# Norm and transpose of the attention inputs moved into the attention's plan, pair by pair

**Profile.** The page is one execution under the profiler, slowest core; times in us unless marked ns, Lnnn a source line. Parts: engine busy times, 40 slices in busy tenths (PEclk is TensorE's granted clock), DMA queues, the critical chain, the costliest instruction groups (busy, mean ns, idle before and its releaser), DMA issues.

```text
span 2480.7 us, 44508 instructions
## 1 busy us (share of the span) xinstructions
PE 2233.5 (90%) x15310; PEld 1720.0 (69%) x15310; DVE 1244.6 (50%) x3538; ACT 1048.0 (42%) x2819; POOL 299.3 (12%) x347
## 2 busy tenths in 40 slices
PE   4999998999968899689999999999879859999998
PEld 3777777677746667477777777777657547777765
DVE  5778874222243522544445444454542267777713
ACT  2777773222223223134444444444312137777811
POOL 0000001111142254000000000000034300000020
PEclk9999999999979899889999999999979969999999
DMA  6888876222245322310000000000232268888600
GB/s 190 204 200 194 203 186 242 86 85 85 67 137 181 121 68 65 85 41 14 11 8 17 11 16 8 11 17 1 93 125 65 78 180 204 198 198 199 145 12 22
DMA packets 149432, 252.52 MB, mean 102 GB/s; under 512 B 14736, under 2 KB 124640, under 8 KB 146544
## 3 DMA queue, kind: packets, MB, share of 16 engines
q1 hardware_dynamic: 138560, 220.31, 32.9%
q0 software_dynamic: 10656, 29.37, 3.7%
HBM read 191.04 MB, written 58.59 MB: 101 GB/s over the span
## 4 chain that ended last, share of the span: by engine, by line
PE 77%; DVE 12%; issue 4%; DMA 4%; ACT 2%; SPq 1%; DVEq 0%; POOL 0%; ACTq 0%; POOLq 0%
PE bank L1687 8%; PE bank L940 8%; PE bank L971 6%; PE bank L1720 6%; PE bank L859 5%; PE bank L855 5%; PE bank L1752 5%; PE bank L885 4%; PE bank L928 4%; PE bank L870 3%; PE bank L846 3%; PE bank L1737 3%; PE bank L923 3%; PE bank L2045 2%; PE bank L2031 2%
## 5 line engine op out<-in xcount | busy, mean ns | idle before, releaser
L940 PE MATMUL bank<-ident,arena 112*125 112x112 f32 x2352 | 371.5, 275 | 3.3 <-DVE arena L1195 0.3
L940 PEld LDWEIGHTS bank<-ident,arena 112*125 112x125 f32 x2352 | 337.3, 188 | 46.4 <-issue 12.0
L1222 ACT ACTIVATE arena<-arena,mx 112x375 f32<-112x375 f32 x512 | 308.6, 604 | 118.5 <-DVE mx L1174 117.9
L1174 DVE CUSTOM_DVE_ANT_0 arena<-bank,maskf 112x375 f32<-112x375 f32 x512 | 273.8, 543 | 81.5 <-PE bank L923 79.4
L923 PE MATMUL bank<-kS,qS 128*112 128x376 f32 x512 | 235.8, 461 | 48.4 <-DMA kS<-key_halves 24.2
L1186 DVE TENSOR_REDUCE mx<-bank 112x1 f32<-112x375 f32 x256 | 128.9, 543 | 240.0 <-PE bank L928 240.0
L1687 PE MATMUL bank<-arena 128*128 x532 | 229.5, 554 | 2.6 <-issue 1.5
L1195 DVE COPY arena<-bank 125x336 f32<-125x336 f32 x448 | 214.6, 503 | 33.5 <-PE bank L940 33.5
L1222 ACT ACTIVATE arena<-bank,mx 112x375 f32<-112x375 f32 x272 | 156.0, 575 | 171.3 <-DVE mx L1186 150.0
L971 PE MATMUL bank<-arena 125*32 125x112 f32 (+1 forms) x4608 | 202.0, 264 | 2.9 <-DVE arena L1195 2.9
L971 PEld LDWEIGHTS bank<-arena 125*32 125x32 f32 (+1 forms) x4608 | 143.7, 118 | 85.6 <-issue 67.9
(11 more groups left out here) (243 smaller groups left out, 3409.9 us busy)
## 6 DMA issues: line engine op xcount, KB each, us to landing
kS<-key_halves SPq DMA_DIRECT2D x256, 188.0 KB, 5.5
qS<-query_halves SPq DMA_DIRECT2D x128, 224.0 KB, 4.5
arena<-in_ctxT SPq DMA_DIRECT2D x64, 376.0 KB, 4.7
key_halves<-arena SPq DMA_DIRECT2D x64, 376.0 KB, 5.1
arena<-in_f_out SPq DMA_DIRECT2D x21, 768.0 KB, 4.6
query_halves<-arena SPq DMA_DIRECT2D x32, 448.0 KB, 3.9
arena<-in_f_up SPq DMA_DIRECT2D x4, 2816.0 KB
arena<-results SPq DMA_DIRECT2D x20, 448.0 KB, 7.7
```

The source lines that it names most:

```text
L940: m = pe.transpose(bank[2 + g % 2][0:KT, k * S:(k + 1) * S], pr[:, g % t.NR, k * KT:(k + 1) * KT], ident[0:S, 0:S])
L1174: dve.tensor_tensor_reduce(sm[:, g % 2, :], bank[g % 2][0:S, 0:SK], maskf[:, :], 1.0, 3e38, ALU.add, ALU.min, mx[:, g % t.NR:g % t.NR + 1])\
L1222: act.activation(pr[:, g % t.NR, :], src, ACT.Exp, bias=mx[:, g % t.NR:g % t.NR + 1], scale=-1.0, accum_out=row_sum(t, b)[:, h:h + 1]).the ...
```

**Timings so far.**

| what | us |
|---|---|
| median of three runs | 2485.0 |
| the profiled execution's own time | 2482.4 |
| its span in the trace | 2480.7 |
| PE busy in the span | 2233.5 |
| first scores of layer 0 start | 49.7 |
| last product of the experts of layer 0 ends, first queries of layer 1 start | 699.1, 725.6 |
| last product of layer 1 ends, first keys of layer 2 start | 1029.2, 1073.9 |
| last product of layer 2 ends, first keys, first scores of layer 3 start | 1972.2, 2011.8, 2029.0 |
| PE, DVE busy in 50 us of layer 0's attention (100 to 150) | 47.0, 40.8 |
| PE, DVE busy in 50 us of layer 2's attention (1300 to 1350) | 49.7, 23.0 |
| granted clock in 700 to 750, 1050 to 1100, 2000 to 2050 | 0.73, 0.79, 0.73 |

**Reference program.**

```python
def ln(x): return (x - mean(x)) / sqrt(var(x) + 1e-5)
for L in range(4):
    x = x + attention[L](ln(x), ctx, ctx)     # heads: 16x16, 1x256, 16x64, 16x16; L0 and L3 masked
    h = ln(x)
    if L < 3:
        x = x + experts[L](h)   # 8 experts, top 1, 2 and 2; L0 and L1 also have a shared gated part
    else:
        x = layernorm(x + mlp(h)) * gamma + beta
```

**Modification.** The norm stage is gone. Its work is a step of the plan: for each pair of batches, reading back and adding the expert results ("in" steps on VectorE), statistics, a root on GpSimd, the normed rows, and a transposing product "x" on TensorE. The first pairs of layers 1 and 2 are done in the tail of the shared part of the experts before, where layer 2's weights and first context are also split. The halves of queries and keys are made from PSUM, the upper on ScalarE and the lower on VectorE, and queries lie in DRAM without the doubling by parity. Biases are added to x by GpSimd. Contexts of layer 1 are asked for ahead of the barrier. x is loaded in pairs and part of the first loads is issued on ScalarE's queue.

```diff
-        def ln_stats(dve, k, of): ...
-        def ln_vector(dve, k): ...
-        def ln_scalar(act, k): ...
-        def ln_tensor(pe, k): ...
+        def row_in(dve, t, pair, i):
+            ...
+            if i < 2 * K:
+                if i == 0:
+                    dve.wait_ge(rows_landed[pair], t.back0 + 16 * K)
+                src = inb(t, pair, k)[:, i % 2, :]
+                if t.L == 1:
+                    ins = dve.tensor_tensor(xb(b), src, xb(b), ALU.add)
+                else:
+                    g = t1[k] if t.L == 2 else t1[4 + k]
+                    ins = dve.scalar_tensor_tensor(out=xb(b), in0=src, scalar=g[:, b:b + 1], in1=xb(b),
+                                                   op0=ALU.mult, op1=ALU.add)
+            elif i < 2 * K + 2:
+                ins = dve.bn_stats(stats[:, b, :], xb(b))
+            elif i < 2 * K + 4:
+                ins = dve.bn_aggr(mv[:, b, :], stats[:, b, :])
+            elif i == 2 * K + 4:
+                ins = dve.tensor_scalar(newton_in[:, pair % 2, :], mv[:, two, 1], EPS, None, ALU.add)
+            elif i == 2 * K + 5:
+                dve.wait_ge(ln.in_rooted, t.L * (B // 2) + pair + 1)
+                ins = dve.scalar_tensor_tensor(out=nmr[:, two], in0=mv[:, two, 0], scalar=-1.0, ...)
+            else:
+                for bb in range(2):
+                    ins = dve.tensor_scalar(inb(t, pair)[:, bb, :], xb(b), rstd[:, b:b + 1], nmr[:, b:b + 1], ...)
+                ins.then_inc(ln.in_xn, 1)
...
 def steps(self):
-            ahead = [s for s, _, _ in a + c]
+            if self.halves:
+                self.before = [("ctx", 0)] + first + last
+                ahead = [("wh", 0), ("ctx", 0)] + k + [("wh", 1)] + v + first + last + [turn] + q
+            elif self.L == 0:
+                ahead = k[:1] + first + last + [turn] + k[1:] + [lower[1], ("mask",), lower[2]] + q + [lower[0]] + v
+            else:
+                ahead = [("mask",)] + k + lower[1:] + v + first + last + [turn] + q + [lower[0]]
+            for pair in range(1, B // 2):
+                first, last, turn = self.norm_in(pair)
+                at = max(0, 2 * pair - 3) * H
+                for step in first:
+                    extras[at].append(step)
+                    at += 1
+                extras[at + 1].append(last[0])
+                extras[at + 2].append(last[1])
+                extras[at + 4].append(turn)
...
-            ahead = [gen("q", 0, o) for o in range(self.NO)]
+            self.before = normed[0][0] + normed[1][0] + normed[0][1] + normed[1][1]
+            ahead = self.before + [normed[0][2], normed[1][2]]
+            ahead += [gen("q", 0, o) for o in range(self.NO)] + normed[2][0]
+            ahead += [("shift", 0, i) for i in range(SHIFT_STEPS)]
...
 att_vector
-                dve.tensor_copy(a[:, 1].bitcast(F32R), a[:, 0]).then_inc(t.split, 1)
-                dve.wait_ge(t.split, at + 1)
-                dve.tensor_tensor(a[:, 2].bitcast(F32R), a[:, 0], a[:, 1], ALU.subtract).then_inc(t.split, 1)
+                    ins = dve.tensor_tensor(keys[:, 1, part - 1, 0:SK].bitcast(F32R), src[:, 0:SK],
+                                            keys[:, 0, part - 1, 0:SK], ALU.subtract)
 att_scalar
+                    ins = act.activation(keys[:, 0, part - 1, 0:SK].bitcast(F32R), src[:, 0:SK], ACT.Copy)
...
 moe_vector
-            collect(dve, f)
+                    if s >= f.tail.start:
+                        next_rows(s - f.tail.start)
+                next_rows(len(f.tail))
...
 sync
             moe_sync(sp, ffn[0])
+            scattered(sp, ffn[0])
+            first_contexts(sp, att[1])
+            sp.wait_ge(stage_done, 3 * 2)
+            sp.dma_start(wR[:, :, :], A["f1_r"]).then_inc(loaded["r1"], 16)
+            later_contexts(sp, att[1])
             sp.wait_ge(stage_done, 3 * 3)
-            sp.dma_start(wR[:, :, :], A["f1_r"]).then_inc(loaded["r1"], 16)
-            both_contexts(sp, att[1])
...
             for L in range(4):
-                ln_tensor(pe, 2 * L)
-                finish(pe, 3 * L)
                 att_tensor(pe, att[L])
-                finish(pe, 3 * L + 1)
+                finish(pe, 2 * L)
                 ffn_tensor(pe, ffn[L])
```

More of the change, by code:

```diff
@@ L95 @@
 PLACE = {
[L96 to L100, removed]
+    0: dict(up=WF_AT + SLOT1 - 22528, out=[TAB_AT], shared=WF_AT + SLOT1, hot=10240),
+    1: dict(up=WF_AT, out=[V_AT], shared=WF_AT + 6144, hot=10240),
+    2: dict(up=WF_AT, out=[10240, 14336], b1=W2A_AT + 2048, b2=W2A_AT, hot=18432),
 }
@@ L136, in __init__ @@
         self.moe = L < 3
+        self.KI = FFN[L - 1]["K"] if L else 0
+        self.NI = 2 * self.KI + 7
         self.G = B * self.H
+        self.before = []
         self.plan = self.numbered(self.steps())
@@ L143, in __init__ @@
         self.index = {s[1:5]: s[5] for s in self.gens}
+        self.in_steps = {s[1:]: n + 1 for n, s in enumerate(
+            s for s in self.plan if s[0] == "in" and s[2] < self.NI - 1)}
         (self.gen_ready, self.scores, self.maxed, self.probs, self.pt_psum, self.pv, self.norm, self.chain, self.pt_sbuf,
@@ L148, in __init__ @@
         if self.stack:
-            self.spilled = sems[f"spilled{L}"]
-            self.split = sems[f"split{L}"]
+            self.spilled, self.upper = sems["spilled"], sems["upper"]
+            self.u0 = 3 * B if L else 0
+            self.s0 = 16 * B if L else 0
             self.stacked, self.stacked8 = sems[f"stacked{L}"], sems[f"stacked8{L}"]
@@ L181, in head, with half_at @@
         return i
+    def half_at(self, b, part):
+        return self.u0 + b * 3 + ((part - 1) % 3 if b == 0 else part) + 1
     def proj(self, b):
@@ L188, in proj, with norm_in @@
         v = [(gen("v", kt, h), 1.37 if self.halves else 0.86, 0) for kt in range(NKT) for h in range(self.VH)]
-        if self.stack:
-            return q + [(("split", b, 0), 0, 0), k[0], (("split", b, 1), 0, 0), k[1], (("split", b, 2), 0, 0)], v
-        return ([(("ctx", b), 0, 0)] if self.halves else []) + q + k, v
+        return q, k, v
+    def norm_in(self, pair):
+        steps = [("in", pair, i) for i in range(self.NI)]
+        return steps[:-2], steps[-2:], ("gen", "x", 2 * pair + 1, 0, 0)
     def late(self, b, norm):
@@ L246, in steps @@
         if H > 1:
-            a, c = self.proj(0)
-            ahead = [s for s, _, _ in a + c]
+            first, last, turn = self.norm_in(0)
+            q, k, v = ([s for s, _, _ in part] for part in self.proj(0))
+            lower = [("lower", 0, part) for part in range(3)]
+            if self.halves:
[14 more added lines that the diff above has]
+                extras[at + 4].append(turn)
             for b in range(B):
@@ L269, in steps @@
             gen = lambda kind, b, o=0: ("gen", kind, b, o, 0)
-            ahead = [gen("q", 0, o) for o in range(self.NO)]
-            for b in range(CHUNK, B, CHUNK):
-                extras[b - 3] += [gen("q", b, o) for o in range(self.NO)]
+            normed = [self.norm_in(pair) for pair in range(B // 2)]
+            self.before = normed[0][0] + normed[1][0] + normed[0][1] + normed[1][1]
+            ahead = self.before + [normed[0][2], normed[1][2]]
+            ahead += [gen("q", 0, o) for o in range(self.NO)] + normed[2][0]
+            ahead += [("shift", 0, i) for i in range(SHIFT_STEPS)]
+            for chunk in range(1, NCH):
+                one, two = normed[2 * chunk], normed[2 * chunk + 1]
+                at = chunk * CHUNK
+                if chunk > 1:
+                    extras[at - 5] += one[0]
+                extras[at - 4] += one[1] + two[0]
+                extras[at - 3] += [one[2]] + two[1] + [("shift", chunk, i) for i in range(2)]
+                extras[at - 2] += [two[2]] + [("shift", chunk, i) for i in range(2, 6)]
+                extras[at - 1] += [("shift", chunk, i) for i in range(6, SHIFT_STEPS)]
             for b in range(B):
@@ L279, in steps @@
                     extras[at + 2].append(gen("r", b))
+            for b in range(CHUNK, B, CHUNK):
+                extras[b - 2] += [gen("q", b, o) for o in range(self.NO)]
         plan = ahead
@@ L680, in ln_std, with halve @@
[L680 to L688, removed]
+        def halve(dve, t, upper, lower, of, n):
+            dve.tensor_copy(upper, of).then_inc(t.halved, 1)
+            dve.wait_ge(t.halved, n + 1)
+            dve.tensor_tensor(lower, of, upper.bitcast(F32), ALU.subtract).then_inc(t.halved, 1)
@@ L689, in ln_vector @@
                 for bb in range(2):
                     b = 2 * pair + bb
-                    ins = dve.tensor_scalar(xnl(k, b), xb(b), rstd[:, b:b + 1], nmr[:, b:b + 1],
+                    ins = dve.tensor_scalar(inb(t, pair)[:, bb, :], xb(b), rstd[:, b:b + 1], nmr[:, b:b + 1],
                                             ALU.mult, ALU.add)
[L693 to L701, removed]
+                ins.then_inc(ln.in_xn, 1)
@@ L703, in fold_tensor @@
+                return
+            ins.then_inc(ln.in_dve, 1)
```

(201 more changed lines are left out.)

468 lines of the change are left out of this document (235 added, 233 removed).

**Forecast.** Bound by TensorE inside the stages and by chains of waits at the head and the joints between experts and next attention. Sum: 17 + 42 + 41 + 28 - 20 + 10 = 118 us less, 2368 us, range 2335 to 2400.

**Effect.** Run time went down by 3.4%.

The changed kernel takes 2402.73 us (median of four runs, 2400.26 to 2407.55), the one before, beside it, 2485.77 us. The ratio is 0.9661, with a 95% interval of 0.9648 to 0.9673: 83 us, or 3.4%, faster. The prediction was 2368 us; the time lies 2.7 us above its range.

The account below looks back on a forecast made before the run.

Parts of the forecast that it names:

- The head: Before layer 0's first scores: keys spilled and stacked while only the first pair is normed; scores near 33, not 49.7, 17 us less.
- From the experts of layer 1 to layer 2: Gap of 44.7 us before first keys: weights' halves, first context and first pair in the tail leave about 3, 41 us less.
- From the experts of layer 2 to layer 3: No shared tail; one pair instead of sixteen rows after read-back; first scores after 29 us instead of 56.8, 28 less.
- From the experts of layer 0 to layer 1: Norms of two pairs in the shared tail and contexts fetched before the stage ends; of 54 us, 42 less.
- GpSimd's shift steps: Between layer 0's experts and layer 1, ahead of the first maximum: they keep about 10 of 54 us.
- Given back: Transposes, 1.0 us a pair, move into stages where TensorE is full; 29 pairs, less what hides in gaps, cost about 20 us.
- a way to a slower kernel: First and last attention: norm steps in VectorE's queue; 8 us per pair gives near 2600 us; slower by over 0.2%: 0.03.
- Returned: Fewer split copies on VectorE, less query traffic, four barriers fewer and a better clock after shorter gaps return some 10 us.

**Why the prediction was half right.**

The kernel went from 2485.8 to 2402.7 us, 83 us less; 118 us less was forecast (2368 us, where the median then known, 2485.0, less 118 is 2367), and the range ended at 2400.

The main cause of the gain is that VectorE's adding back and norming of the attention inputs no longer stands alone between the stages. With all pairs put ahead of each layer's first queries again, and the rest of the change kept, the kernel took 2446.7 us, 44 us slower. In the profiled executions 83 us came back outside the attention's scores and 32 us inside them went away. In layer 1 a part of the 83 was transfers queued in another order. With the work for the first pairs, and the splitting of layer 2's weights and first context, moved from inside the shared tail of the experts to behind it, the kernel took 2417.6 us, so that placement is worth 15 us. Asking for layer 1's contexts ahead of the barrier is worth 6 us: 2409.0 us without it. The three make 65 of the 83 us, if they add up. What is left, the head's other savings, barriers and the read-back by pairs, was not tried alone.

Step by step:

- The head, 17 us less because only the first pair is normed ahead of the first scores: measured 14.5 (first scores at 35.2 instead of 49.7). Right, a little large.
- From the experts of layer 1 to layer 2, 41 us less, with the work in the shared tail: from the last product to the first keys 44.7 us became 1.8. From scores to keys the gap shrank by 42.9 us, and 3.9 came back before the first scores. Right.
- From the experts of layer 2 to layer 3, 28 us less, with one pair of batches instead of all 16 behind the read-back: from the last product to the first scores 56.8 us became 23.6, 33 less, and 34.0 from scores to scores. Right in mechanism, a little small.
- From the experts of layer 0 to layer 1, 42 us less: this is the step that failed most. The way to the first scores shrank by 19.7 us. The prediction then counted a chain entry of 27.8 us, the contexts' transfer, as time in which TensorE stood still. TensorE's own wait for it was 8.5 us (it worked until 762.3, and the transfer landed at 770.8), and asking for the contexts late again made the scores of layer 1 only 5.7 us longer. A DMA entry in the chain has the length of the transfer, and earlier batches were computed under it.
- The prediction kept about 10 us there for GpSimd's shift steps. With those steps and layer 1's bias additions on GpSimd cut to a sixteenth, the rest of the sums left out, the kernel took 2402.0 us, the same within some 5 us: no price of that size.
- Given back, 20 us for the transposes that move into stages where TensorE is full: this step failed too. 32 us were given back, 15 in layer 1, 9 each in layers 2 and 3 and nothing in layer 0. About 17 of them are more busy time of TensorE, near the 20, and 15 us are TensorE idle, which the sum put at nothing; the hold-up by VectorE's queue stood in the prediction only as a way to a slower kernel. The price of a pair was misread: 1.0 us is a group of four in a gap where the granted clock was 0.50 (1052 to 1060), in the flow it takes 0.54 to 0.58, and 27 pairs and not 29 moved into the flow. Doing the 27 groups twice cost 7 us. In layer 1 TensorE was idle for 12.3 us against 4.1 with all pairs ahead; it waited for VectorE 7.3 us against 2.4 and for ScalarE 5.8 against 2.5, and VectorE had 16 us more to do. In layer 3 it waited for VectorE's steps on the heads' sums for 6.2 us against 0.5. That fits norm steps holding up the attention's own steps in an ordered queue; it was read from the traces and not isolated by a run. The Trainium skill, "PSUM — Partial Sum Buffer", section "Engine vs sequencer instructions", states that VectorE's queue is strictly first in, first out, which would be the way it happens; the chain of layer 1, with a pair's steps at 745.3 to 747.3 us ahead of the next maximum at 748.9, agrees.
- Returned, 10 us for fewer copies, less traffic, fewer barriers and a better clock: inside the stages of layers 0 and 3, without norm steps between the scores, the new halves and the old take the same (653.9 and 654.5 us). The clock did get better at the gaps (0.70 before, 1.00 after around layer 2's first keys), but that is already in the gaps' differences. As a gain of its own the term is about zero. The cheaper halves have another use: two copies more on VectorE for each half made the kernel 37 us slower (2440.1 us). In layer 0's attention (100 to 350 us) VectorE was busy 40.0 of 50 us before and 37.8 with the norm steps in, so the halves made the room for them.

Against the sum: 14 us of the miss are the contexts and the gap to layer 1 (about 27 us saved there instead of 42: 19.7, and 7.8 for the stall that was in the scores), 12 us the price of spreading, 10 us the returned term, 4 us the head and layer 2, less 6 us at layer 3. That is 34 of 35 us.

**What to carry to other kernels.**

Serial work between two stages can be moved under a stage that another engine paces. Budget what it costs there, on the engine that sets the pace and as queue room of the engine that runs it; here 32 us were returned for 83 us saved. Before a row's time is used as a price, look at the granted clock beside it: the same four transposes took 1.0 us at 0.50 and 0.54 to 0.58 us in the flow. Read a stall from the wait of the engine that stood still, not from the length of the DMA entry on the chain. Where steps are to be added to an ordered queue that is 80% busy, as VectorE's was here, take something out of it first; here the same relief without the new steps bought nothing (653.9 against 654.5 us).

**What was not expected of the hardware.**

A group of four transposes of 112 columns takes 0.54 to 0.58 us in the flow, yet a second such group right behind it in 27 places added only 7.3 us to TensorE's busy time and 7 us to the kernel, 0.27 us each, and nothing to the scores of layers 1 and 2 (84.3 and 694.6 us, against 84.4 and 694.7). The length of a group of products was not what one more of them costs.

The spill of batch 1's query halves, 224 KB, took 10.6 us from issue to landing in layer 0 and 10.9 us in layer 3, against a median of 2.8 us for this transfer. TensorE stood for only 4.1 and 3.5 us behind them, each time for the stacked keys that came next. Here is the chain after, at the second of them; what held these two up stays open.

```profile
1961.12 10.95 DMA query_halves<-arena
```
